# First-layer weights behind the first adjacency block, measured in the last batch; other TensorE orders

**Trace summary.** One profiled execution on the slowest core, in us unless ns is written; L12 is line 12 of the kernel. 1 busy time (PEld: TensorE's weight loads), 2 busy tenths in 40 slices (PEclk: granted clock), 3 DMA queues, 4 the chain that ended last, 5 costly groups with the idle time before them and its releaser, 6 DMA issues.

```text
span 98.7 us, 3074 instructions; the slowest of 8 cores (96.8 to 98.7 us)
## 1 busy us (share of the span) xinstructions
PE 87.9 (89%) x1270; PEld 74.8 (76%) x1270; DVE 59.4 (60%) x224; ACT 40.7 (41%) x85; POOL 17.9 (18%) x39
## 2 busy tenths in 40 slices
PE   0993889687999899998999999998899999999990
PEld 0332457467986799995999948974699999999990
DVE  2361697989917893879998786412388085415121
ACT  6000699695711970027302268577256054200000
POOL 2110122224530089500002007123100000000000
PEclk9999999997599999999999999999999999999999
DMA  2989999920000000000000000000000000002211
GB/s 56 244 218 320 312 327 344 311 79 7 3 0 0 0 7 0 0 7 0 3 7 3 0 0 7 0 0 0 7 0 0 7 0 0 7 0 62 69 35 53
DMA packets 3037, 6.15 MB, mean 62 GB/s; under 512 B 336, under 2 KB 1616, under 8 KB 3024
## 3 DMA queue, kind: packets, MB, share of 16 engines
q1 hardware_dynamic: 3024, 5.97, 20.2%
HBM read 5.44 MB, written 0.52 MB: 60 GB/s over the span
## 4 chain that ended last, share of the span: by engine, by line
PE 66%; ACT 11%; DVE 10%; DMA 7%; issue 2%; SPq 1%; DVEq 0%; ACTq 0%
PE psW L499 8%; PE psW L497 8%; PE psW L496 8%; DMA A<-in_adj_dram 7%; PE psW L417 5%; ACT ATh L286 4%; PE psT L496 4%; PE psT L499 4%; PE psT L497 4%; PE psY L499 4%; PE psY L496 4%; PE psY L497 3%; ACT Zh L304 3%; ACT xn L280 3%; DVE ATl L733 2%
## 5 line engine op out<-in xcount | busy, mean ns | idle before, releaser
L496 PE MATMUL psW<-Zh,ATh 128*128 128x128 f16 x136 | 23.8, 219 | 0.6 <-ACT Zh L304 0.6
L499 PE MATMUL psW<-Zl,ATh 128*128 128x128 f16 x136 | 23.7, 219 | 0.3 <-DVE Zl L743 0.3
L497 PE MATMUL psW<-Zh,ATl 128*128 128x128 f16 x136 | 23.8, 219 | 0.0
L496 PEld LDWEIGHTS psW<-Zh,ATh 128*128 128x128 f16 x136 | 13.3, 98 | 1.0 <-ACT Zh L304 0.9
L499 PEld LDWEIGHTS psW<-Zl,ATh 128*128 128x128 f16 x136 | 13.3, 98 | 0.7 <-DVE Zl L743 0.7
L497 PEld LDWEIGHTS psW<-Zh,ATl 128*128 128x128 f16 x136 | 13.3, 98 | 0.1
L496 PE MATMUL psT<-Zh,ATh 128*128 128x128 f16 x76 | 13.2, 219 | 0.0
L497 PE MATMUL psT<-Zh,ATl 128*128 128x128 f16 x76 | 13.1, 219 | 0.0
L499 PE MATMUL psT<-Zl,ATh 128*128 128x128 f16 x76 | 13.1, 219 | 0.0
L441 PE MATMUL psW<-idle_src,ident_bf 128*128 128x512 bf16 x30 | 10.0, 449 | 2.6 <-ACT ident_bf L326 2.6
L286 ACT ACTIVATE ATh<-A,scale 128x1024 f16<-128x1024 f32 x8 | 8.9, 1141 | 5.3 <-DVE scale L701 5.3
(11 more groups left out here) (194 smaller groups left out, 203.3 us busy)
## 6 DMA issues: line engine op xcount, KB each, us to landing
A<-in_adj_dram SPq DMA_DIRECT2D x8, 512.0 KB, 10.4
x_in<-in_x_dram SPq DMA_DIRECT2D x2, 256.0 KB, 3.5
out_dram<-result SPq DMA_DIRECT2D x8, 64.0 KB, 1.6
w_in<-in_L_gnn_weight_dram SPq DMA_DIRECT2D x1, 448.0 KB, 14.8
w_in<-in_L_gnn_Ws_dram SPq DMA_DIRECT2D x1, 192.0 KB, 3.3
bias_b<-in_L_gnn_bias_dram SPq DMA_DIRECT2D x1, 64.0 KB, 14.2
```

What stands on the lines that cost most here:

```text
L496: nc.tensor.matmul(y_tile(p, t), h, z[:, k, :], start=first, stop=False)
L497: nc.tensor.matmul(y_tile(p, t), l, z[:, k, :], start=False, stop=False)
L499: last = nc.tensor.matmul(y_tile(p, t), h, zl[:, k, :], start=False, stop=(k == M - 1 and (p != 2 or t % 2 == 1)))
```

**Timings so far.**

- time, median of 3 runs: 101.04 us (100.84 to 101.54)
- the profiled execution's own time: 100.69 us
- its span, slowest core (core 2): 98.7 us
- spans of all cores: 96.8 to 98.7 us
- PE busy: 87.9 us (89%)
- DVE busy: 59.4 us (60%)
- ACT busy: 40.7 us (41%)
- mean granted TensorE clock: core 2 0.981, core 6 0.982, core 5 0.998, others 1.000

**Reference program.**

```python
# x (8,1024,128) f32; adj (1024,1024) f32, sparse
h = relu(layernorm(x))
A0 = adj with zero diagonal;  d = 1/sqrt(rowsum(A0));  L = -(d A0 d)
T1 = L h;  T2 = 2 L T1 - h
x = x + h W[0] + T1 W[1] + T2 W[2] + bias
h = relu(layernorm(x))
x = x + h V0 + sum over k=1..3 of adj^k h (Vk + V(k+3))    # both adjacencies are adj
```

**Modification.** The weights' transfer moves behind block 0, and their gram matmul from the first batch to the last; the slots of `gmax`, `scale` and `back` move by one accordingly. ScalarE's normalisations between the first blocks, the fillers, and the places of `batch_maximum(5)` and `batch_total(5)` change. `product_behind` walks k outside and t inside for its head, the head of p = 4 grows from 3 to 4 tiles, and in p = 2 column 4 is done as a column, with `hv_products(6)` ahead of column 3. Index edits that only follow the slots are left out.

```diff
-BATCHES = ((0, 1), (2,), (3,), (4,), (5, 6), (7, 8))
+BATCHES = ((0,), (1,), (2,), (3,), (4, 5), (6, 7, 8))
...
-            return r + 1
+            return r
...
             sp.dma_start(x_in[:, 0:Q, :], x[:, 0:Q, :]).then_inc(x_landed[0], 16)
+            sp.dma_start(x_in[:, Q:M, :], x[:, Q:M, :]).then_inc(x_landed[1], 16)
+            load_block(0)
             sp.dma_start(wcat[0][:, :, :], w0).then_inc(w0_landed, 16)
-            sp.dma_start(x_in[:, Q:M, :], x[:, Q:M, :]).then_inc(x_landed[1], 16)
-            for r in range(M):
+            for r in range(1, M):
                 load_block(r)
...
-            normalise(0, x_in, tiles(0)[:3])
+            normalise(0, x_in, range(0, 3))
             adjacency_hi(1)
-            normalise(0, x_in, range(3, M - 1))
+            normalise(0, x_in, range(3, 5))
             adjacency_hi(2)
-            normalise(0, x_in, range(M - 1, M))
+            normalise(0, x_in, range(5, M))
...
             keep_clock_up(psW[0], 10)
-            pe.wait_ge(w0_ready, 2)
-            gram_of([wcat[0][:, i, :] for i in range(NB[0])], gram_bank(0)).then_inc(gram, 1)
-            keep_clock_up(psW[0], 3)
+            keep_clock_up(psW[0], 6)
             adjacency_gram(0)
-            keep_clock_up(psW[0], 1)
+            keep_clock_up(psW[0], 2)
             batch_total(0)
             keep_clock_up(psW[0], 4)
             adjacency_gram(1)
-            keep_clock_up(psW[0], 1)
+            keep_clock_up(psW[0], 2)
             batch_total(1)
             keep_clock_up(psW[0], 2)
             adjacency_gram(2)
-            keep_clock_up(psW[0], 3)
+            keep_clock_up(psW[0], 4)
...
             adjacency_gram(4)
-            keep_clock_up(psW[0], 1)
+            keep_clock_up(psW[0], 2)
             batch_total(3)
...
             adjacency_gram(5)
-            keep_clock_up(psW[0], 2)
+            keep_clock_up(psW[0], 4)
             batch_total(4)
             pe.wait_ge(xn_act, M)
             norm_transposes(1, psW[3])
+            pe.wait_ge(w0_ready, 2)
+            gram_of([wcat[0][:, i, :] for i in range(NB[0])], gram_bank(M)).then_inc(gram, 1)
             adjacency_gram(6)
             split_degrees(2)
             adjacency_gram(7)
             split_degrees(3)
-            keep_clock_up(psW[0], 2)
             batch_total(5)
+            for t in tiles(0):
+                first_products(t)
             split_degrees(4)
-            for t in range(M):
+            for t in tiles(1):
                 first_products(t)
             second_products(0)
             split_degrees(5)
             second_products(1)
             split_degrees(6)
+            keep_clock_up(psT[0], 1)
             split_degrees(7)
...
             def product_behind(p, head, last):
 
-                for t in range(head):
-                    product(p, t, range(M - 2))
-                for t in range(head):
-                    product(p, t, range(M - 2, M))
+                for k in range(M):
+                    for t in range(head):
+                        product(p, t, [k])
...
             hv_products(5)
+            hv_products(6)
             column_of_product(3)
-            hv_products(6)
             hv_products(7)
+            column_of_product(4)
             for t in range(M):
-                product(2, t, range(Q, M))
+                product(2, t, range(Q + 1, M))
             product_behind(3, 4, M)
-            product_behind(4, 3, M)
+            product_behind(4, 4, M)
...
             adjacency_lo(3, slice(2, M))
+            batch_maximum(5)
             adjacency_lo(4)
-            batch_maximum(5)
-            adjacency_lo_head(5)
             dve.wait_ge(dve_step, batch_scale(5))
-            adjacency_lo(5, slice(2, M))
+            adjacency_lo(5)
```

More of the change, by code:

```diff
@@ L782, in _ @@
             dve.wait_ge(scaled, len(BATCHES))
-            nc.vector.tensor_scalar(k0[:, :], scale[:, 0:1], 1 / 4, 2.0 ** 40, ALU.mult, ALU.min)
+            nc.vector.tensor_scalar(k0[:, :], scale[:, M:M + 1], 1 / 4, 2.0 ** 40, ALU.mult, ALU.min)
             adjacency_lo(6)
@@ L789, in _ @@
             dve.wait_ge(dve_step, n_back)
-            nc.vector.scalar_tensor_tensor(root_in[:, :], deg_ps, LEAST_DEGREE, back[:, 1:M + 1], ALU.max,
+            nc.vector.scalar_tensor_tensor(root_in[:, :], deg_ps, LEAST_DEGREE, back[:, 0:M], ALU.max,
                                            ALU.mult).then_inc(root_in_ready, 1)
@@ L817, in _ @@
             n_c0 = step(nc.vector.tensor_scalar(c0[:, :], frinv[:, :], k0[:, :], None, ALU.mult))
-            n_2 = step(nc.vector.tensor_tensor(drho[:, :], rinv[:, :], gmax[:, 1:M + 1], ALU.mult))
-            nc.vector.tensor_reduce(squares[:, 0:1], gmax[:, 1:M + 1], AX.X, ALU.max)
-            nc.vector.tensor_scalar(squares[:, 4:5], gmax[:, 0:1], 1.0, None, ALU.mult)
+            n_2 = step(nc.vector.tensor_tensor(drho[:, :], rinv[:, :], gmax[:, 0:M], ALU.mult))
+            nc.vector.tensor_reduce(squares[:, 0:1], gmax[:, 0:M], AX.X, ALU.max)
+            nc.vector.tensor_scalar(squares[:, 4:5], gmax[:, M:M + 1], 1.0, None, ALU.mult)
             dve.wait_ge(dve_step, n_c0)
@@ L827, in _ @@
             dve.wait_ge(dve_step, n_c0)
-            n_alpha = step(nc.vector.scalar_tensor_tensor(alpha0[:, :], dinv[:, :], c0inv[:, :], back[:, 1:M + 1],
+            n_alpha = step(nc.vector.scalar_tensor_tensor(alpha0[:, :], dinv[:, :], c0inv[:, :], back[:, 0:M],
                                                           ALU.mult, ALU.mult))
@@ L894, in _ @@
             dve.wait_ge(dve_step, n_c1)
-            n_alpha = step(nc.vector.scalar_tensor_tensor(alpha1[:, :], dinv[:, :], c1inv[:, :], back[:, 1:M + 1],
+            n_alpha = step(nc.vector.scalar_tensor_tensor(alpha1[:, :], dinv[:, :], c1inv[:, :], back[:, 0:M],
                                                           ALU.mult, ALU.mult))
@@ L898, in _ @@
             n = step(inverse_power(c2[:, :], c2inv[:, :], 0))
-            nc.vector.tensor_scalar(ev2[:, :], back[:, 1:M + 1], c2inv[:, :], None, ALU.mult)
+            nc.vector.tensor_scalar(ev2[:, :], back[:, 0:M], c2inv[:, :], None, ALU.mult)
             dve.wait_ge(dve_step, n_q)
@@ L907, in _ @@
             n_4 = step(nc.vector.tensor_scalar(c4inv[:, :], c3inv[:, :], q2p[:, :], 2.0, ALU.mult, ALU.mult))
-            nc.vector.tensor_scalar(ev3[:, :], back[:, 1:M + 1], c3inv[:, :], None, ALU.mult)
+            nc.vector.tensor_scalar(ev3[:, :], back[:, 0:M], c3inv[:, :], None, ALU.mult)
             dve.wait_ge(dve_step, n)
@@ L911, in _ @@
             dve.wait_ge(dve_step, n_4)
-            n_ev = step(nc.vector.tensor_scalar(ev4[:, :], back[:, 1:M + 1], c4inv[:, :], None, ALU.mult))
+            n_ev = step(nc.vector.tensor_scalar(ev4[:, :], back[:, 0:M], c4inv[:, :], None, ALU.mult))
             weights_lo()
```

**Forecast.** It took a serial setup, then TensorE from 32 us on, to bound the kernel. Gains of 0.8 + 0.5 + 1.5 = 2.8 us gave 98.2 us, taken as 98.4 us for new waits; range 97.4 to 99.8.

**Outcome.** New time over old: 0.974, so faster.

The changed kernel takes 98.56 us (median of 4, 98.1 to 98.73) against 100.94 us for the kernel before run beside it (median of 4, 100.5 to 101.54): a ratio of 0.974, 95% interval 0.971 to 0.978, so 2.4 us less. The profiled execution took 98.63 us; its slowest core spans 96.6 us, and all eight span 95.1 to 96.6 us. Ratios and their intervals leave out the runs in which the slowest core was disturbed; medians of times, counts of cores and spans of cores at full clock are taken over all runs of a kernel.

A forecast was written before the change was run, and what follows sets the result against it.

The forecast's parts named there:

- The third product of the adjacency: Third adjacency product: seventh state product ahead of a column and a fifth column fill 1.7 us of TensorE idle; saves 1.5 us.
- The start: Setup up to the degrees: first block 0.5 us earlier, products about 1.3 us earlier by the moved maximum; degrees 0.8 us earlier.
- The second product: Second adjacency product: spreading states over three tiles saves 1.0 us; 0.5 us kept, as the next transposes need a normalised tile.
- The danger: TensorE's clock falls on more cores and longer, costing 1.5 us twice, 101.4 us; slower by over 1% given 0.02.

**Why the prediction was right, and where it was not.**

The forecast was 98.4 us, faster, and the time is 98.56 us. One of its three terms was right. The two others, 1.3 us together, did not come, and about as much came from a cause that it named only as a danger: that the number fits is in part luck. The sum that the runs show has two parts. A core at full clock went from 96.9 to 95.8 us (1.1 us), all of it from the order of the third product of the adjacency. And the slowest core, which sets the time, went from 1.9 us above that (98.8 us) to 0.75 us above it (96.55 us), since TensorE's clock no longer fell to half on some core of nearly every run. That is 2.25 us of the 2.4. Each part was measured alone too: the order of the third product 1.3 us, the new order of the setup 1.3 us.

1. *The third product of the adjacency would gain 1.5 us, since TensorE did 0.34 us of matmuls in the 2.1 us in which it waited for the last two states, and a fifth column and an earlier seventh state product fill that time.* Right, and the main cause. With this order alone in the kernel before, it took 99.40 us in place of 100.72, and a core at full clock 95.6 us in place of 96.9. From the first state of that product to the last result the whole change takes 35.62 us in place of 37.15 us, 1.53 us less. The pauses of TensorE there shrank from 1.55 to 0.05 us. The gain was kept since the products behind ran without a pause: four tiles with k outside take 12 matmuls, 0.67 us, per state, while VectorE makes one in 0.55 us. The last state came 0.4 us earlier and not 0.6, which cost nothing, as column 4 covered it.

2. *The start would gain 0.8 us: 0.5 us from the first block landing earlier and more from the last maximum no longer standing behind a split.* Wrong. The degrees were complete at 28.58 us after 28.47 us before, medians over the cores. The first block landed about 0.3 us earlier over all traces, 0.16 us in this pair, and not 0.5. The step that failed was to follow TensorE's chain only, and to read it off the slowest core: the 4.35 us of the products there were at half clock, and on a core at full clock the same 20 matmuls took 2.76 us. The products did begin earlier, but the degrees also need the split and the zeroed diagonal of the last block. On a core at full clock that chain ended at 27.92 us before the change, and TensorE reached the sum that reads it at 28.00 us: there was 0.08 us to gain. After the change four splits of VectorE of 1.2 to 1.5 us stand behind the last maximum, and two diagonals on GpSimd took 1.23 and 1.14 us beside them (0.29 us alone), so the chain ended at 28.25 us on the same core. The prediction had said that VectorE was full there and still took the gain. With everything up to the first product changed and nothing behind it, a core at full clock took 96.8 us, against 96.9.
   On the diagonals: the Trainium skill, page "SBUF — State Buffer", section "SBUF: two separate sides", says that VectorE with two SBUF inputs and GpSimd reading SBUF take the same ports as an exclusive lock. The rows agree: the splits read two inputs from SBUF, and on all 16 cores of the two traces a diagonal that began 0.05 us or more behind the start of a split ended 0.14 to 0.16 us behind its end.

3. *The second product would gain 1.0 us inside and keep 0.5, as the next transposes need a normalised tile behind VectorE's work.* The mechanism was right and both sizes wrong: inside, TensorE's pauses shrank by 0.74 us (from 1.07 to 0.33), and nothing was kept. TensorE was earlier at the transposes and waited 0.8 us for the normalised tiles. With k walked outside and t inside in the heads, and nothing else changed, a core at full clock took 96.9 us, as before, and the same wait stood there. Half was an allowance; that the normalised tile would come no earlier had been read from its row, and it left nothing to keep.

4. *The danger: fewer fillers and f32 products would let the granted clock fall on more cores, for 101.4 us.* The effect was real and its sign was the other way. It is the second cause of the gain. (The premise was a slip: the change has eight fillers more in all; only the two ahead of the last total are gone.) Before, the granted clock of TensorE stood at half (1.2 of 2.4 GHz) for about 4 us of the setup in some cores (of nine that were traced with the old order of the setup, in five from about 23 us on and in four earlier), and such a core took 1.7 us longer at the median. 139 of 376 cores of the kernel before had it, nearly every run had at least one, and after the change 0 of 32. The prediction counted the cores' own times but read the slowest core's dip as something the change could only worsen; a term of 1 us was missing, with the sign of the wait just in front of the dip, which the change shortens.
   What removes it is neither the fillers (alone: 26 of 96 cores, 101.22 us against 100.87) nor the place of the weights' transfer (back in front: 2 of 32). It is the order of the setup, which with the old fillers took 99.53 us against 100.87 and had 4 of 48 cores. That order works only as a whole. Moving the last maximum ahead of the split alone made the kernel slower, 102.63 against 101.10 us, with 57 of 96 cores at the lower clock, since TensorE then waited 1.1 to 1.3 us for that split instead of 0.85 us for the maximum; 0.5 us of the loss was on cores at full clock too. Leaving the maximum behind the split and placing the products between the degree sums took 100.12 us, with 23 of 48. Both together leave two waits of 0.3 us, with four products between them. Across all these kernels the share of cores that lost the clock goes with the length of TensorE's wait at 21 to 24 us, and in the traces no fall lay there with the two short waits (32 cores), 5 of 32 cores with the wait of 0.85 us and 6 of 16 with a longer one. The fall is still a matter of chance: many cores with the long wait kept their clock, and why one loses it and another doesn't is not shown.
   The Trainium skill, page "TensorE: Matmul & The Clock Gate", section "Why this matters for your kernels", names idle gaps between bursts of matmuls as what drops the clock. The traces agree in kind and not in size: the gaps that it warns of are longer than the waits here, and on core 2 of the kernel before the clock fell to half right behind a wait of 0.85 us. The measurement decides.

The name of the change speaks of the weights; its gain came from elsewhere. What stays open: the clock still falls now and then with the new setup. With everything up to the first product changed and the products walked as before, it did on 2 of 32 cores, which spanned 99.9 and 100.6 us; the one that was traced had waited 1.31 us for a late adjacency block at 16 us. All kernels with the new order of the setup together have 8 of 144. That the whole change had none in 4 runs is in part luck. Nor is it settled whether the transfer in front of the first block would be 0.4 us better, as a set of runs moves that figure by as much.

**What to carry to other kernels.**

In a program on several cores the time is that of the unluckiest one: look at the granted clock of each core first, and at the wait that stands in front of its fall, since a wait of less than 1 us that costs a core at full clock nothing can cost the slowest 1.7 us. Read durations for a sum off a core at full clock: the slowest one's can be those of half the clock. Before crediting an earlier step, follow all of its consumer's producers; where another one is as late, the gain comes back as a wait. Where work is moved ahead on one engine, look at what the engine that reads it asks for next: if that is what was pushed back, its order has to change too.

**What the runs showed that was not expected.**

- The granted clock fell after short waits. Kernels whose TensorE waited about 0.85 us at 21 to 24 us lost it on 27 to 37% of the cores, with 0.95 to 1.3 us on 48 to 59%, with two waits of 0.3 us on 0 to 8%; these shares hold falls behind earlier waits too. The same kernel had it on different cores in each run.
- A core whose clock stood at half for about 4 us showed a mean of 0.98 to 0.983 and took about 1.7 us longer; with about 7 us of it the mean was 0.965 or 0.966. One fall at 18 us cost its core nothing, as a later wait went away with it.
- A diagonal of 128x128 on GpSimd took 0.29 us alone, and also when it began within 0.04 us of the start of a split of VectorE. When it began 0.05 us or more behind that start it lasted until the split was over, up to 1.27 us.
- Ten more fillers made a core at full clock 0.5 us slower.
